# Per-bank waits, a bias folded into an eviction, and half of the RMS-norm tail on GpSimd in a fused adaLN block

## The diff under test

The first V matmul of a bank waits for the eviction of that K bank alone, where all of V waited for the last of the eight. `proj_b` is spread over the partitions ahead of the expert projection (its tile moves to another place in the on-chip memory, over the first half of `y_buf`), and the eviction of the projection adds it; the tail's addition of it is gone. The spreading of the other row stays behind the projection. In the tail, odd tiles have their addition, square, product with `s3_b` and last addition on GpSimd, even tiles on VectorE; `y_buf` and `h2tm` swap roles. The sum over columns and the reciprocal stay on VectorE for all tiles. ScalarE's order is as before, its waits follow the engine that does the tile.

```diff
@@ -112,7 +112,7 @@
     h1 = _place(nc, arena, "h1", [128, DC, S], BF16, 0)
     attn_fm = _place(nc, arena, "attn_fm", [128, DC, T], BF16, 0)
     combined = _place(nc, arena, "combined", [128, DC, T], BF16, 0)
-    pb_b = _place(nc, arena, "pb_b", [128, D], F32, 16 * KB)
+    pb_b = _place(nc, r245, "pb_b", [128, D], F32, 16 * KB)
     s3_b = _place(nc, arena, "s3_b", [128, D], F32, 24 * KB)
     h2 = _place(nc, arena, "h2", [128, DC, T], BF16, 32 * KB)
     wo_bf = _place(nc, arena, "wo_bf", [128, DC, 1024], BF16, 32 * KB)
@@ -526,16 +526,18 @@
                             waits=[("sT", wslot_t[hf + 2])])
         for tcc in range(32):
             w = []
-            if tcc == 0:
-                w = [vld[0], vld[1], ("sV", k_ev[7])]
-                if g == 0:
-                    w.append(("sG", g_init2))
+            if tcc % 4 == 0:
+                w = [("sV", k_ev[tcc // 4])]
+                if tcc == 0:
+                    w += [vld[0], vld[1]]
+                    if g == 0:
+                        w.append(("sG", g_init2))
             for dc in range(DC):
                 vmm = mm(pbs(tcc // 4, (tcc % 4) * 128, (tcc % 4) * 128 + 128),
                          h1[:, dc, tcc * 128:(tcc + 1) * 128],
                          qkvbf[:, 2 + dc // 8, (dc % 8) * 128:(dc % 8) * 128 + 128],
                          start=(dc == 0), stop=(dc == DC - 1),
-                         inc=(tcc == 31 and dc == DC - 1),
+                         inc=(tcc % 4 == 3 and dc == DC - 1),
                          waits=w if dc == 0 else ())
         wslot_t[2] = vmm
         wslot_t[3] = vmm
@@ -992,6 +994,13 @@
     PHASE_MARKS.append(("p5", len(B.ops["tensor"])))
     phase_gate("p5")
 
+    ld_pb = load("sLpn", pbfm[:, :], bass.AP(proj_b, 0, [[1, 128], [128, DC]]),
+                 slow=True)
+    ld_nw = load("sLpn", nwfm[:, :], bass.AP(norm_w, 0, [[1, 128], [128, DC]]),
+                 slow=True)
+    pbb_v = build_bcast(pb_b, lambda c: pbfm[:, c:c + 1],
+                        extra=[("sLpn", 32), ("sT", B.n("sT")),
+                               ("sV", comb_done_v)])
     pj_ev = {}
     pslab_free = {}
     experts_t = B.n("sT")
@@ -1022,26 +1031,20 @@
                         pslab[:, dc, :], start=(dc == 0), stop=(dc == DC - 1),
                         inc=(dc == DC - 1), waits=w if dc == 0 else ())
             pj_ev[(fc, tc)] = v_op(
-                lambda e, bank=bank, tc=tc, fc=fc: e.tensor_copy(
-                    proj_out[:, tc, fc * 512:(fc + 1) * 512], bank[:, :]),
-                inc=True, waits=[("sT", lm)])
+                lambda e, bank=bank, tc=tc, fc=fc: e.tensor_add(
+                    proj_out[:, tc, fc * 512:(fc + 1) * 512], bank[:, :],
+                    pb_b[:, fc * 512:(fc + 1) * 512]),
+                inc=True, waits=[("sT", lm), ("sV", pbb_v)])
         pslab_free[fc] = B.n("sT")
     proj_v = B.n("sV")
     proj_t = B.n("sT")
-    PHASE_MARKS.append(("p6a", len(B.ops["tensor"])))
-    phase_gate("p6a")
-
-    ld_pb = load("sLpn", pbfm[:, :], bass.AP(proj_b, 0, [[1, 128], [128, DC]]),
-                 slow=True)
-    ld_nw = load("sLpn", nwfm[:, :], bass.AP(norm_w, 0, [[1, 128], [128, DC]]),
-                 slow=True)
-    pbb_v = build_bcast(pb_b, lambda c: pbfm[:, c:c + 1],
-                        extra=[("sLpn", 32), ("sT", proj_t)])
     s3fm = v_op(lambda e: e.tensor_mul(nwfm[:, :], nwfm[:, :],
                                        modfm[:, 5, :]),
                 inc=True, waits=[("sLpn", 32)])
     s3b_v = build_bcast(s3_b, lambda c: nwfm[:, c:c + 1],
-                        extra=[("sV", s3fm)])
+                        extra=[("sV", s3fm), ("sT", proj_t)])
+    PHASE_MARKS.append(("p6a", len(B.ops["tensor"])))
+    phase_gate("p6a")
 
     st_marks = {}
     last_v6 = {}
@@ -1051,8 +1054,9 @@
         sl = tc % 2
         hv = []
         for grp in range(4):
-            w = [("sV", s3b_v), ("sV", proj_v), ("sT", pj_done),
-                 ("sV", last_v6.get(tc - 2, 0))]
+            w = [("sV", s3b_v), ("sV", proj_v), ("sT", pj_done)]
+            if tc >= 2:
+                w.append(last_v6[tc - 2])
             if grp >= 2:
                 w.append(("sS", hv[grp - 2]))
             elif tc >= 2:
@@ -1069,18 +1073,17 @@
                 PS[:, sl * 2 + grp % 2, :]),
                 inc=True, waits=[("sT", lm)]))
         h2tm_done[tc] = hv[-1]
-        v1 = v_op(lambda e, tc=tc, sl=sl: e.scalar_tensor_tensor(
-            y_buf[:, sl, :], proj_out[:, tc, :], 1.0, h2tm[:, sl, :],
-            ALU.mult, ALU.add), inc=True, waits=[("sS", hv[-1])])
-        v2 = v_op(lambda e, sl=sl: e.tensor_add(h2tm[:, sl, :], y_buf[:, sl, :],
-                                                pb_b[:, :]),
-                  inc=True, waits=[("sV", v1)])
-        v_op(lambda e, sl=sl: e.tensor_mul(y_buf[:, sl, :], h2tm[:, sl, :],
-                                           h2tm[:, sl, :]),
-             waits=[("sV", v2)])
+        w_op = v_op if sl == 0 else g_op
+        wsem = "sV" if sl == 0 else "sG"
+        v1 = w_op(lambda e, tc=tc, sl=sl: e.tensor_add(
+            y_buf[:, sl, :], proj_out[:, tc, :], h2tm[:, sl, :]),
+            inc=True, waits=[("sS", hv[-1])])
+        vm = w_op(lambda e, sl=sl: e.tensor_mul(h2tm[:, sl, :], y_buf[:, sl, :],
+                                                y_buf[:, sl, :]),
+                  inc=True, waits=[(wsem, v1)])
         v3 = v_op(lambda e, sl=sl: e.reduce_sum(rrms_s[:, sl * 2:sl * 2 + 1],
-                                                y_buf[:, sl, :], AX),
-                  inc=True)
+                                                h2tm[:, sl, :], AX),
+                  inc=True, waits=[(wsem, vm)])
         s1 = s_op(lambda e, sl=sl: e.activation(
             rrms_s[:, sl * 2 + 1:sl * 2 + 2], rrms_s[:, sl * 2:sl * 2 + 1],
             AF.Sqrt, bias=consts[:, 1:2], scale=consts[:, 2:3]),
@@ -1089,22 +1092,22 @@
             rrms_s[:, sl * 2 + 1:sl * 2 + 2], rrms_s[:, sl * 2 + 1:sl * 2 + 2]),
             inc=True, waits=[("sS", s1)])
         s2 = s_op(lambda e, sl=sl: e.activation(
-            y_buf[:, sl, :], h2tm[:, sl, :], AF.Identity,
+            h2tm[:, sl, :], y_buf[:, sl, :], AF.Identity,
             scale=rrms_s[:, sl * 2 + 1:sl * 2 + 2]),
             inc=True, waits=[("sV", v4)])
-        v5 = v_op(lambda e, sl=sl: e.tensor_mul(h2tm[:, sl, :], y_buf[:, sl, :],
+        v5 = w_op(lambda e, sl=sl: e.tensor_mul(y_buf[:, sl, :], h2tm[:, sl, :],
                                                 s3_b[:, :]),
                   waits=[("sS", s2)])
         xw = [(f"sSt{sl}", st_marks.get(tc - 2, 0))]
-        v6 = v_op(lambda e, tc=tc, sl=sl: e.tensor_add(
-            xout[:, sl, :], h2tm[:, sl, :], x2[:, tc, :]),
+        v6 = w_op(lambda e, tc=tc, sl=sl: e.tensor_add(
+            xout[:, sl, :], y_buf[:, sl, :], x2[:, tc, :]),
             inc=True, waits=xw)
-        last_v6[tc] = v6
+        last_v6[tc] = (wsem, v6)
         B.op("scalar",
              lambda e, tc=tc, sl=sl: e.dma_start(
                  out=bass.AP(yout, tc * 128 * D, [[D, 128], [1, D]]),
                  in_=xout[:, sl, :]),
-             inc=(f"sSt{sl}", 16), waits=[("sV", v6)], auto=False)
+             inc=(f"sSt{sl}", 16), waits=[(wsem, v6)], auto=False)
         st_marks[tc] = 16 * (tc // 2 + 1)
     B.op("scalar", lambda e: None,
          waits=[("sSt0", 64), ("sSt1", 64)] +
```

## The computation

```python
mod = (silu(c) @ wmod).reshape(B, 6, 1, -1)
sa, ca, ga, sb, cb, gb = mod[:,0], mod[:,1], mod[:,2], mod[:,3], mod[:,4], mod[:,5]
h = layernorm(x) * (1 + ca) + sa
x = x + ga * attention(h)              # 16 heads of 128, 8 KV heads, D = 2048
h = layernorm(x) * (1 + cb) + sb
def ffn(x):                            # x is h here
    full_w = top2_softmax_weights(x @ router_w + router_b)      # 8 experts
    combined = einsum('etf,te->tf', silu(x @ expert_w[e] + expert_b[e]), full_w)
    out = combined @ proj_w + proj_b
    y = x + out
    rms = sqrt(mean(y * y, axis=-1) + 1e-6)
    return norm_w * (y / rms)
return x + gb * ffn(h)
```

## Baseline

| | before |
|---|---|
| median of 4 runs | 3972.55 us (3969.86 to 3975.69) |
| profiled execution, its own time | 3975.37 us |
| its span on the slowest core (core 4) | 3973.8 us |
| spans of the cores | 3953.2 to 3973.8 us |
| busy: PE, DVE, ACT, POOL | 69%, 28%, 26%, 7% |
| PE waits for DVE kg (K eviction) | 52.7 us, 8 times, longest 6.7 us |
| granted TensorE clock, 1211 to 1219 us | 0.69 |
| granted TensorE clock, 1219 to 1242 us | 1.00 |
| granted TensorE clock, 3802 to 3972 us (the tail) | 0.50 |

### Profiler output for the unedited kernel

One profiled execution on the slowest core, in us unless ns is written; L12 is line 12 of the kernel. 1 busy time (PEld: TensorE's weight loads), 2 busy tenths in 40 slices (PEclk: granted clock), 3 DMA queues, 4 the chain that ended last, 5 costly groups with the idle time before them and its releaser, 6 DMA issues.

```text
span 3973.8 us, 46373 instructions; the slowest of 8 cores (3953.2 to 3973.8 us)
## 1 busy us (share of the span) xinstructions
PE 2724.7 (69%) x17695; PEld 1446.7 (36%) x17938; DVE 1102.1 (28%) x2105; ACT 1033.9 (26%) x1284; POOL 292.8 (7%) x372
## 2 busy tenths in 40 slices
PE   3444375857676776767676786179999999996620
PEld 1121142534444453524344442134444444442320
DVE  2554512021202011121202042622332322331156
ACT  1221315234160706243250700311121111120022
POOL 1011100000000000000000001001111111111000
PEclk9765688979798897979797978589999999998855
DMA  8799710010101010010100056247787778762201
GB/s 159 165 202 194 138 16 7 7 16 6 17 1 22 1 22 1 8 15 6 17 4 9 1 127 128 22 42 70 67 77 67 69 67 69 70 64 43 42 32 53
DMA packets 374556, 212.84 MB, mean 54 GB/s; under 512 B 326210, under 2 KB 350786, under 8 KB 367170
## 3 DMA queue, kind: packets, MB, share of 16 engines
q0 software_dynamic: 343568, 151.05, 33.3%
q1 hardware_dynamic: 29618, 50.43, 4.2%
q10 hardware_dynamic: 1152, 8.39, 0.5%
HBM read 352.48 MB, written 8.39 MB: 91 GB/s over the span
## 4 chain that ended last, share of the span: by engine, by line
PE 54%; ACT 17%; DVE 14%; DMA 8%; issue 5%; POOL 1%; DVEq 1%; ACTq 0%; POOLq 0%
PE p L224 41%; ACT pt L671 14%; PE ps L224 13%; DMA wm_bf<-wmod 6%; DVE kg L517 1%; DVE sc L590 1%; DMA pslab<-proj_w 1%; DVE bno L358 1%; ACT h L466 1%; DVE h L412 1%; DVE pt L580 1%; DVE h L864 1%; DMA wo_bf<-wo_t 1%; DVEq L1125 1%; DVE bno L819 1%
## 5 line engine op out<-in xcount | busy, mean ns | idle before, releaser
L224 PE MATMUL p<-h,webf 128*128 128x512 bf16 x4010 | 897.3, 384 | 14.1 <-DVE wbc L301 9.2
L671 ACT ACTIVATE pt<-ps,bias_g,consts 128x1024 bf16<-128x1024 f32 x512 | 616.6, 1204 | 138.2 <-PE ps L224 99.2
L224 PEld LDWEIGHTS p<-h,webf 128*128 128x128 bf16 x4096 | 404.5, 99 | 505.3 <-issue 34.1
L224 PE MATMUL p<-vtm,pt 128*128 128x129 bf16 x4096 | 345.2, 231 | 192.5 <-ACT pt L671 189.1
L224 PEld LDWEIGHTS p<-vtm,pt 128*128 128x128 bf16 x4096 | 267.7, 103 | 432.8 <-issue 431.5
L966 ACT ACTIVATE silu_r<-p,befm 128x512 bf16<-128x512 f32 x256 | 175.9, 687 | 751.9 <-PE p L224 739.7
L224 PE MATMUL ps<-qg,kg 128*128 128x512 bf16 x928 | 314.5, 420 | 10.1 <-ACT bias_g L620 3.6
L224 PE MATMUL p<-h,qkvbf 128*128 128x512 bf16 x992 | 258.3, 402 | 91.6 <-ACT h L466 37.1
L980 DVE TENSOR_TENSOR tmp_bf<-silu_r,wbc 128x512 bf16<-128x512 bf16 x224 | 155.0, 692 | 541.9 <-ACT silu_r L966 530.3
L224 PE MATMUL ps<-wm_bf,sfm 128*1 128x512 bf16 x384 | 152.0, 551 | 127.6 <-DMA wm_bf<-wmod 127.6
L612 ACT ACT_TABLE_LOAD x7 | 9.0, 1283 | 852.1 <-DVE sc L611 852.1
(11 more groups left out here) (146 smaller groups left out, 2052.6 us busy)
## 6 DMA issues: line engine op xcount, KB each, us to landing
webf<-expert_w POOLq DMA_DIRECT2D x128, 512.0 KB, 7.4
xst<-xb SPq DMA_DIRECT2D x48, 1024.0 KB, 7.2
wm_bf<-wmod POOLq DMA_DIRECT2D x96, 512.0 KB, 12.8
qkvbf<-wq_t POOLq DMA_DIRECT2D x32, 256.0 KB, 3.7
wo_bf<-wo_t POOLq DMA_DIRECT2D x32, 256.0 KB, 17.8
pslab<-proj_w POOLq DMA_DIRECT2D x32, 256.0 KB, 8.2
yout<-xout ACTq DMA_DIRECT2D x8, 1024.0 KB, 3.9
qkvbf<-wk_t POOLq DMA_DIRECT2D x16, 256.0 KB, 4.5
```

The lines of the kernel that those rows point to most:

```text
L224: e.matmul(o, l, r, start=st, stop=sp), inc=inc, waits=waits)
L671: em = s_op(lambda e, sb=sb, g=g: e.activation(pt[:, sb, :], PS[:, sb * 2:(sb + 1) * 2, :], AF.Exp, bias=bias_g[:, g % 2:g % 2 + 1], scale ...
```

## Measured

New time over old: 0.9865, so faster.

The changed kernel takes 3919.38 us (median of 5 runs, 3916.28 to 3922.05). The ratio to the kernel before is 0.9865, with a 95% interval of 0.9852 to 0.9878, so it is faster by 1.2 to 1.5%. In some executions of any of these kernels the cores of one die show a lower granted clock and take longer; all times here are from the other executions, and all stages are read on cores that were not slowed. The profiled execution's span is 3915.4 us on core 4, its cores lie between 3895.9 and 3915.4 us.

A forecast was written before the change was run, and what follows sets the result against it. The prediction took three serial stretches to change: K to V, the wait for the first slab, and the tail. Its terms, 42 + 16 + 15 + 19 - 38, made 54 us faster: 3918 us, range 3893 to 3945 us.

The forecast's parts named there:

- The idle time and the clock: Between K and V: 42 us less TensorE idle time over eight groups, plus 16 us from a clock that holds.
- The spreading of proj_b under the wait for the first slab: Before the projection: proj_b's 16.8 us spreading moves into the 16.43 us slab wait, some 4 us showing; 15 us gained.
- The tail: Tail's serial chain: 19 us gained by one addition less in eight tiles, 38 us lost by 16 GpSimd operations.

## Looking back

### Why the prediction was right, and where it was not

The main cause of the gain is that V no longer waits for all eight K evictions. With these waits as its only change the kernel took 3902.53 us, 70 us and 1.5 to 2.0% less than the kernel before; the whole change gives 53 us, or 1.2 to 1.5%. Everything else in the change, taken together, costs about 16 us.

**The idle time and the clock: right, and a little small.** The prediction said 42 us less idle time and 16 us from a clock that holds, 58 in all. TensorE's wait for the evictions went from 52.7 to 9.9 us, 43 less. The first 256 V matmuls of a group went from about 16.8 to 14.45 us, 2.35 in each of eight, 19 us in place of 16: the granted clock in V's first 8 us was 0.69 before and is 1.00. The stage as a whole lost 68.4 us. The remaining 7, which the prediction had at nothing, lie behind V, where the change edits nothing. TensorE's idle time ahead of Q is 3.4 to 3.6 us before and 3.4 to 3.8 after, but the clock falls there less often. These are two such stretches, the first of the kernel before (clock 0.62 from 1245.8 to 1249.8 us), the second of the changed kernel (1.00 from 994 to 998 us):

```profile
1245.80 15.44 PE L224 MATMUL p<-h,qkvbf 128*128 128x512 bf16 x62 [3.61 <-DVE vtm L544]
...
993.78 13.76 PE L224 MATMUL p<-h,qkvbf 128*128 128x512 bf16 x62 [3.61 <-DVE vtm L546]
```

From the first V eviction to the first Q eviction it took 17.4 to 17.7 us where the clock held, and 18.7 to 20.2 where it fell. It held in 6 of the 64 groups of all cores before, and in 39 after, as it did in 39 with the waits as the only change. That is 4.7 us a core, and the rest of the groups is 2.7 shorter. So the waits bring it; why the clock holds there more often is not shown.

The Trainium skill, "TensorE: Matmul & The Clock Gate", under "What's actually happening", says that the gate has two rates, 1.2 and 2.4 GHz, and that its watch runs free and is not reset when a kernel starts, so the point of change varies. The runs agree that the point varies: with V held to the fourth eviction and 3.61 us of idle time in each of two groups, the mean clock over the first 4 us or so was 0.70 in one and 1.00 in the other.

**The spreading of proj_b under the wait for the first slab: wrong.** The prediction counted 15 us gained, 13 of them since the 16.8 us of spreading would move into the wait for the slab and only 4 would show. The wait did not overlap. The change calls the spreading before the line that records how many TensorE operations the slab's loads must wait for; the spreading's matmuls count on the same semaphore, so the loads were issued after them. That stage grew by 22.5 us, while the stretch behind the projection shrank by 18.8 (16.8 of spreading, and the 2 us of clock that the prediction named): a loss of 3.7 us in place of a gain of 15. Moving that one line up, so that the loads went out at the experts' end, took the time from the experts' end to the projection's first matmul from 37.4 to 22.1 us and the kernel to 3905.15 and 3905.57 us in its two runs. Even then 7.3 us show (22.1 less 14.8), not 4, since the spreading starts 3.2 us behind the loads and then takes 19 us, with the granted clock at 0.50 (1.2 GHz); behind the projection its 16.8 us began at 1.00. The step of the prediction that failed is reading an idle stretch as free room without following what starts the load that ends it; the order of the two was in the diff.

**The tail: right in mechanism, with GpSimd dearer in the forecast than it was.** The prediction had one serial chain, 19 us less for the dropped addition and 38 more for 16 operations on GpSimd at 4.7 us each. With all tiles on VectorE the tail took 152.7 us, 19.2 below the kernel before; with odd tiles on GpSimd 183.2, so GpSimd costs 30.5. Its operations took 4.49, 4.49, 4.07 and 3.60 us, mean 4.16, against VectorE's 2.29. No overlap came back in return: ScalarE's store of a tile waits for its last operation, and the next tile's copies stand behind it. The Trainium skill, "GPSIMD Engine Reference", under "Performance versus the Vector engine", gives 4497 ns for a two-input float addition of 2,048 columns against 2293 on VectorE, and the 4.49 and 2.29 us here agree.

**The sum.** The prediction's terms came to -54: -58, -15, +19. Measured: -68.4, +3.7 and +11.3, or -53.4, beside -53.2 in the medians. The forecast of 3918 us was right to 1.4 us because the 19 us lost on the spreading were offset by 10 us in attention and 8 in the tail; that closeness is luck, and no evidence for the terms.

### What to carry to other kernels

Where one engine evicts many banks and the next stage refills them, wait bank by bank; count the clock too, since an idle stretch of TensorE can be paid again in the matmuls that follow (here 2.35 us after 6.58 us of it, 1.6 in most groups after 3.61, nothing after 1.23). Before work is moved into a wait, find what issues the transfer that ends the wait, and check that its counter is taken ahead of the moved work. An engine split of a chain gained nothing here, while another in-order queue, here the one that stores the tiles, kept the tiles one behind the other; it only added the slower engine's price.

### What the runs showed that was not expected

GpSimd's price for a two-input operation of 2,048 columns depended on its operands: 4.49 us for two different float tiles, 4.07 with one of them bfloat16, 3.60 for a tile times itself, while VectorE took 2.29 us for all three. And 3.61 to 3.75 us of idle time between K and V cost the clock in 58 of the 64 groups of one execution and nothing in the other six. Ahead of Q, an idle time of 3.4 to 3.8 us cost it in 58 of 64 groups in the kernel before and in 25 of 64 in the changed one.
